# The first expert layer in two halves of 512 tokens, and the first expert's scale operations inside the threshold rounds

**Trace summary.** One profiled execution on the slowest core, in us unless ns is written; L12 is line 12 of the kernel. 1 busy time (PEld: TensorE's weight loads), 2 busy tenths in 40 slices (PEclk: granted clock), 3 DMA queues, 4 the chain that ended last, 5 costly groups with the idle time before them and its releaser, 6 DMA issues.

```text
span 3735.6 us, 170474 instructions
## 1 busy us (share of the span) xinstructions
PE 3447.3 (92%) x69265; PEld 2425.2 (65%) x69265; DVE 2340.6 (63%) x9086; ACT 1661.8 (44%) x7685; POOL 235.4 (6%) x182
## 2 busy tenths in 40 slices
PE   7999999999999999999688862899999999999999
PEld 6999999999999999999544431344444444444444
DVE  6666666666666666666677777747575666666461
ACT  2555555555555555555366642313232322333230
POOL 1000000000000000000000001020201111111101
PEclk9999999999999999999799985999999999999999
DMA  2000000000000000000044431031313222222211
GB/s 84 10 10 10 8 10 10 8 10 10 10 8 10 10 10 8 10 10 8 25 139 140 140 144 71 28 108 63 90 55 83 63 75 67 70 70 68 74 54 23
DMA packets 118304, 178.03 MB, mean 48 GB/s; under 512 B 75322, under 2 KB 75322, under 8 KB 109379
## 3 DMA queue, kind: packets, MB, share of 16 engines
q1 hardware_dynamic: 99522, 126.51, 9.5%
q0 software_dynamic: 18688, 50.34, 6.4%
HBM read 126.47 MB, written 50.35 MB: 47 GB/s over the span
## 4 chain that ended last, share of the span: by engine, by line
PE 83%; DVE 7%; ACT 5%; issue 4%; DMA 1%; DVEq 0%; POOL 0%; POOLq 0%; ACTq 0%; SPq 0%
PE bank L524 38%; PE bank L683 18%; PE bank L665 17%; PE bank L566 5%; PE bank L609 3%; ACT arena L805 3%; PE bank L584 1%; ACT arena L811 1%; PE bank L631 1%; DVE arena L1356 1%; DVE arena L1090 1%; DVE arena L1057 1%; DVE arena L1436 0%; DVE arena L1051 0%; DVE arena L1066 0%
## 5 line engine op out<-in xcount | busy, mean ns | idle before, releaser
L524 PE MATMUL bank<-arena 128*128 128x32 f16 x49152 | 1405.5, 177 | 52.1 <-ACT arena L811 2.5
L524 PEld LDWEIGHTS bank<-arena 128*128 128x128 f16 x49152 | 1302.9, 96 | 172.4 <-ACT arena L811 111.2
L1017 DVE TENSOR_TENSOR_SCAN bank<-arena 128x32 f32<-128x32 f32 x2048 | 476.7, 233 | 530.6 <-ACT arena L805 514.0
L683 PE MATMUL bank<-arena 128*128 128x512 f16 x3072 | 677.0, 379 | 2.2 <-DVE arena L1470 2.2
L665 PE MATMUL bank<-arena 128*128 128x512 f16 x3072 | 669.3, 380 | 0.0
L805 ACT ACTIVATE arena<-bank 128x16 f32<-128x16 f32 x2048 | 384.3, 188 | 634.4 <-PE bank L524 634.4
L665 PEld LDWEIGHTS bank<-arena 128*128 128x128 f16 x3072 | 298.1, 97 | 364.1 <-issue 4.9
L683 PEld LDWEIGHTS bank<-arena 128*128 128x128 f16 x3072 | 295.1, 97 | 358.2 <-issue 4.0
L566 PE MATMUL bank<-arena 128*128 128x64 bf16 x10240 | 465.2, 192 | 0.0
L1025 DVE TENSOR_TENSOR arena<-arena 128x16 f16<-128x16 f32 x2048 | 361.7, 177 | 138.9 <-ACT arena L815 0.4
L811 ACT ACTIVATE arena<-bank 128x16 f16<-128x16 f32 x2048 | 379.7, 185 | 142.0 <-DVE bank L1017 0.8
(11 more groups left out here) (202 smaller groups left out, 2390.8 us busy)
## 6 DMA issues: line engine op xcount, KB each, us to landing
arena<-fc_t_dram SPq DMA_DIRECT2D x64, 1024.0 KB, 9.1
arena<-x_scan_dram SPq DMA_DIRECT2D x128, 128.0 KB, 2.3
arena<-x_feat_dram POOLq DMA_DIRECT2D x16, 1024.0 KB, 6.6
out_dram<-arena SPq DMA_DIRECT2D x64, 256.0 KB, 2.1
xn_rows<-arena SPq DMA_DIRECT2D x64, 256.0 KB, 2.1
arena<-d_dram SPq DMA_DIRECT2D x1, 2048.0 KB, 7.2
arena<-fc_b_dram SPq DMA_DIRECT2D x8, 256.0 KB, 9.9
arena<-wh_t_dram SPq DMA_DIRECT2D x1, 1024.0 KB
```

The costliest lines, as they stand in the source:

```text
L524: ins = nc.tensor.matmul(step_sums(par, m, s), w[:, k, m * P:(m + 1) * P], step_states(h, k), start=False, stop=False, skip_group_check=True)
L683: ins = nc.tensor.matmul(banks[2 + c % 2][:, :], mid[:, a, f, c * P:(c + 1) * P], fc2_hl[:, b, f, :], start=(f == 0 and (a, b) == (0, 0)), ...
L1017: v.tensor_tensor_scan(step_v(j).rearrange("p c w -> p (c w)"), gate[:, c, :].rearrange("p c w -> p (c w)"), zl[par][:, s, c, :].rearrange ...
```

**Starting point.**

- Median time: 3737.43 us
- Profiled execution: 3737.27 us, span 3735.6 us
- Mean granted TensorE clock: 0.973
- TensorE matmul busy: 3447.3 us (92%)
- VectorE busy: 2340.6 us (63%)
- ScalarE busy: 1661.8 us (44%)
- First-layer matmuls (L665): 3072, 669.3 us
- Second-layer matmuls (L683): 3072, 677.0 us

**Computes.**

```python
probs = jax.nn.softmax(xn @ router_w.T + router_b, axis=-1)     # 8192 tokens, 8 experts
gates, idx = jax.lax.top_k(probs.T, cap)                        # cap = 1024 tokens for each expert
xe = xn[idx]                                                    # (8, 1024, 512)
hmid = jnp.einsum('ech,efh->ecf', xe, fc1_w) + fc1_b[:, None, :]   # fc1_w: (8, 2048, 512)
hmid = jax.nn.gelu(hmid, approximate=False)
ye = jnp.einsum('ecf,ehf->ech', hmid, fc2_w) + fc2_b[:, None, :]
out = zeros.at[idx].add(ye * gates) / gate_sums
```

**Patch.** In the first layer of every expert the 32 blocks run as 16 weight blocks for tokens 0 to 511, then the same 16 for tokens 512 to 1023; before, the two halves alternated. ScalarE's bias and VectorE's destination follow. For the first expert, chunks 4 to 7 are turned and moved at blocks 4 to 7 instead of ahead of block 0. In the choice of tokens the maxima of the first expert's weights are taken from round 5 (before: 10), and two of its twelve scale operations stand in each of rounds 24 to 29 (before: all behind the rounds).

```diff
# TensorE, pe_expert
-            for f in range(F):
-                if first:
+            for j in range(2 * F):
+                half, f = j // F, j % F
+                if first and half == 0:
                     nc.tensor.wait_ge(w_lo_ready, f + 1)
-                for half in range(2):
-                    j = 2 * f + half
...
+                if first and j in LATE_XE_AT:
+                    pe_xe_t(0, LATE_XE_AT[j])
+                if first and j % 2 == 0 and 2 <= j < 2 + 2 * LN:
+                    pe_list(1, (j - 2) // 2, in_fc2, LIST_BANK[1])
+                if f == 0:
+                    nc.tensor.wait_ge(xtr_moved, e * CT + (half + 1) * (CT // 2))
...
+        LATE_XE_AT = {4 + n: CT // 2 + n for n in range(CT // 2)}
...
-            for c in range(CT):
+            for c in range(CT // 2):
                 pe_xe_t(0, c)
             pe_expert(0)
# ScalarE, act_expert, and the moves ahead of it
-                                         ACT.Gelu, bias=fc1_bias[par][:, j // 2:j // 2 + 1],
+                                         ACT.Gelu, bias=fc1_bias[par][:, j % F:j % F + 1],
                                          scale=scales[:, 4:5]).then_inc(mid_f32_ready, 1)
+                    if isinstance(e, int) and e == 0 and j + 1 in LATE_XE_AT:
+                        move_xe(0, LATE_XE_AT[j + 1])
...
-            for c in range(CT):
+            for c in range(CT // 2):
                 move_xe(0, c)
# VectorE, the rounds
-        EARLY_MAX = {10 + f: f for f in range(F)}
-        EARLY_RED = 10 + F
+        EARLY_MAX = {5 + f: f for f in range(F)}
+        EARLY_RED, EARLY_SCALE = 5 + F, 24
...
-            def w_scale(e, layer):
+            def w_scale_parts(e, layer):
...
+            first_scale = w_scale_parts(0, 0)
             for r in range(BITS):
...
+                if r >= EARLY_SCALE:
+                    next(first_scale, None)
+                    next(first_scale, None)
                 v.wait_ge(count_done, r + 1)
...
-            w_scale(0, 0)
+            for _ in first_scale:
+                pass
             v.wait_ge(slots_turned, 1)
# VectorE, dve_expert
-                    f, cols = j // 2, slice((j % 2) * 512, (j % 2 + 1) * 512)
+                    f, cols = j % F, slice(j // F * 512, (j // F + 1) * 512)
```

More of the change, by code:

```diff
@@ new lines, in pe_expert @@
+                if first and j in LATE_XE_AT:
[4 more added lines that the diff above has]
+                    nc.tensor.wait_ge(xtr_moved, e * CT + (half + 1) * (CT // 2))
+                if not (first and j < 4):
+                    nc.tensor.wait_ge(mid_f32_ready, e * (2 * F) + j - 3)
+                if j == 3 and more:
+                    nc.tensor.wait_ge(got_ready, 1 if first else e + 2)
@@ L670, in pe_expert @@
+                for k in range(K):
+                    for a, b in PARTS:
+                        ins = nc.tensor.matmul(banks[4 + j % 4][:, :], fc1_hl[:, a, f, k, :],
+                                               xe_t[:, b, k, half * 512:(half + 1) * 512],
+                                               start=(k == 0 and (a, b) == (0, 0)),
+                                               stop=(k == K - 1 and (a, b) == (1, 0)))
+                ins.then_inc(mid_pre, 1)
             nc.tensor.wait_ge(mid_ready, (e + 1) * (2 * F))
@@ L1332, in w_scale @@
                     link(ins())
+                    yield
                 if layer == 0:
                     link(v.tensor_tensor(sc[4], sc[1], small[:, 19:20], ALU.mult))
+                    yield
                     link(v.scalar_tensor_tensor(sc[13], sc[10], small[:, 21:22], sc[11], ALU.mult, ALU.add))
+                    yield
                     for ins in pow2(sc[13], sc[6], sc[7], sc[12]):
                         link(ins())
+                        yield
                 else:
@@ L1343, in w_scale @@
                 v.sem_inc(scale_ready, 1)
+            def w_scale(e, layer):
+                for _ in w_scale_parts(e, layer):
+                    pass
             def w_lo(e, layer, f):
```

**Predicted.** TensorE's wait for the first expert's gathered chunks was taken to bound the changed stretch. Savings of 13.6 - 0.3 + 0.6 = 13.9 us, with everything later shifting along, gave 3723.5 us, range 3720 to 3728.

**Outcome.** About level: a run takes 0.37% less time than it did.

The changed kernel took 3722.13 us (median of nine runs, 3718.58 to 3724.75) against 3737.13 us for the kernel before in the same sets (nine runs, 3729.44 to 3738.12). The ratio is 0.9963, with a 95% interval of 0.9953 to 0.9973. The time fell by 15.0 us between the medians, and 3722.13 us lies inside the forecast range. The profiled execution has a span of 3720.2 us, 15.4 us shorter than before.

The account below looks back on a forecast made before the run.

Parts of the forecast that it names:

- Block 0 was to start 13.6 us sooner: First expert's first layer: the first block needs only chunks 0 to 3, moved by 2307.11 us, against a 2320.75 us start.
- The stretch that the second expert's list paces: First layer's first half: list matmuls 0.36 us, two blocks 5.34 us, waiting 1.36 us; this chain moves forward whole.
- 0.3 us lost to the late chunks: Chunks 4 to 7 turned ahead of blocks 4 to 7: two sets just fit each 1.36 us wait; 0.3 us loss.
- the clock to rise in much the same way: TensorE's clock after the earlier first block: expected to rise much as before; no size of its own given.
- The scale operations were to give 0.6 us net: Choice of tokens: 1.6 us saved behind the slot row, 1.0 us given back in the rounds, net 0.6 us.
- The saving behind the slot row: Between slot row and next wide operation: only the turned slots then bound that operation, near 2274.9 us; 1.6 us saved.
- The price of putting two of the operations into each of six rounds: Rounds lengthened by two linked scale operations: 0.19 us pitch and 0.2 us waiting a round, 1.0 us given back.
- The rival: All experts' 3072 first-layer matmuls: new block order costs some 7 ns each, 21 us, about 3745 us; slower given 0.02.

**Why the prediction was right.**

**The forecast of 3723.5 us held: 3722.1 us were measured.** The main cause of the gain is that the first block of the first expert's first layer no longer waits for the last four of its eight chunks of tokens. Counted from the first matmul of the first expert's list, it starts after 23.97 us instead of 37.45 us. With this part of the change alone the kernel took 3722.6 us against 3735.2 us (ratio 0.9965, 0.9951 to 0.9979); with the new block order but all eight chunks ahead of block 0, 3734.9 us (ratio 1.0001).

**Block 0 was to start 13.6 us sooner; it started 13.48 us sooner.** The step took the end of ScalarE's fourth move as the new start, and in the trace that move released it, after a wait of 1.21 us. The size holds for an execution like the profiled one: it counts a slow issue of the fifth of the eight gathers, which took 4.82 us there. In one other trace, of the kernel with all eight chunks still ahead of block 0, that issue took 1.44 us and block 0 came after 32.83 us, which would leave some 8.9 us to gain. One profile could not tell which of the two is usual, so it is in part luck that the size came out so closely.

**The stretch that the second expert's list paces was to move forward whole, with 0.3 us lost to the late chunks.** It moved forward whole, but the late chunks cost nothing that shows. List matmuls stayed 6.8 to 6.9 us apart, as before; turning a chunk took 0.61 us inside the list's idle time, and no late chunk was waited for. The loss of 0.2 us (13.48 us gained at block 0, 13.25 us at the second layer) came close to the forecast for another reason, the clock. The first four blocks took 8.06 + 6.99 = 15.05 us at mean granted clocks of 0.66 and 0.76, against 7.70 + 6.67 = 14.37 us at 0.69 and 0.80 before (0.5 is the lower of the clock's two levels, 1.2 GHz, and 1.0 the upper, 2.4 GHz; a mean between them is a rise within the stretch); the list's own waits took up some of it. This varies from run to run: in the kernel with the late chunks but the threshold rounds as before the same blocks took 7.46 + 6.58 us at 0.71 and 0.81, and from block 0 to the second layer it was 105.1 us, against 105.7 us before and 105.9 us in the changed kernel. The prediction expected the clock to rise in much the same way; over these four blocks that was right to within 0.7 us.

**The scale operations were to give 0.6 us net; they gave 1.05 us.** The saving behind the slot row, the wide operation that numbers the chosen tokens, was right (1.6 us foreseen, 1.66 measured). The price of putting two of the operations into each of six rounds was over-estimated: 1.0 us foreseen, 0.61 measured. The first scale operation starts at 2258.44 us, before the operation ahead of it ends at 2258.52 us, so that a pair needs less than two full steps of 0.19 us. With the new rounds alone the time did not change beyond its uncertainty (ratio 0.9995, 0.9986 to 1.0005), and only the trace shows that microsecond.

**The rival was that the new block order costs all eight experts some 7 ns a matmul.** It costs nothing that shows: the 3072 first-layer matmuls sum to 669.2 us with the new order alone, 669.3 us before, where the rival asked for some 21 us more.

**Where the 15.4 us between the two profiled spans (3735.6 and 3720.2 us) come from:** 13.25 us from the late chunks, 1.05 us from the rounds, 1.2 us from work ahead of the rounds that the change does not touch, and -0.1 us from all that follows. The change itself thus accounts for 14.3 us, where 13.9 us were forecast; the 1.2 us are chance. The 1309 us behind the first layer kept their length, so the gain was passed on whole.

**Why the old wait was so long.** The prediction took the late chunks' landing from the trace without asking for its cause. In the traces of the kernel before, with the 4 MB load of the next weights held until the chunks had landed, block 0 came 5.9 us sooner; with VectorE also idle while these chunks were asked for, it came 9.5 us sooner. The times bear this out only in part: 3732.5 us against 3735.2 us with the load held (ratio 0.9990, 0.9980 to 1.0000), and no clear difference with VectorE stopped as well (3730.2 us against 3731.2 us, ratio 0.9994, 0.9984 to 1.0003). The change makes neither faster, and the fifth gather's issue still took 4.80 us; it lets four blocks of matmuls run before the chunks are needed, and so hides both.

**What to carry to other kernels.**

When a layer waits for gathered data, order its blocks so that the first half of them needs only the first half of the data, and put the late turning into waits that already pace the stretch; check in the trace that the late pieces land before their new place. Small linked operations can go into another loop's waits, but price them by the loop's lengthening: here twelve of them gave back 0.6 of 1.7 us. When the times scatter by several microseconds for reasons outside the change, read a small step as a distance between two events of the same execution.

**What the runs showed of the hardware that was not expected.**

VectorE's work can hold up the issue of a gather on GpSimd for several microseconds. Six traces show the first expert's sixteen low weight parts (on VectorE, one operation for each weight block) running without a pause beside the eight gathers. In five of them the fifth gather's issue took 4.80 to 4.86 us, while its neighbours took 0.94 to 1.19 us. In the kernel before, it ended at 2307.59 us, 0.82 us behind the last low part at 2306.77 us. In the changed kernel it ended at 2305.33 us, again 0.82 us behind the last part (2304.51 us); its rows, the low parts without the first of them, and the fifth gather:

```profile
2294.49 10.02 DVE L1363 SCALAR_TENSOR_TENSOR arena<-arena 128x512 f16<-128x512 f32 x15
2300.53 4.80 POOL L1606 DMA_INDIRECT arena<-xn_rows,arena  x1 [0.50 <-issue]
```

The distance is 0.82 us in the other three as well, and one of these had the load of the next weights held back, so the load is not what held the gather. In the sixth trace the issue took 1.44 us beside the same work, and with VectorE stopped, in one trace, 0.95 us.

The Trainium skill, "SBUF — State Buffer", sections "SBUF: two separate sides" and "Who interferes with whom", says that a VectorE instruction with two SBUF inputs contends with a GpSimd instruction that reads SBUF, and that the loser blocks for the winner's whole instruction. The low parts have two SBUF inputs, and the run with VectorE stopped agrees with a contention. But one low part takes 0.74 us, while the gather was held for some 3.9 us more than its neighbours, across several of them; and four gathers ahead of it were issued at their usual pace beside the same operations. Why only the fifth loses, no run here shows.
